# A state-space scan: second x projection in halves, a ring of C rows, a first row by fp32 matmuls, ten staged states, y added by VectorE

## The diff under test

The second x projection (for the row directions) is done in two halves, at the ends of runs 0 and 1, into one PSUM bank and an xdbl buffer of its own, for which four of the sixteen C row buffers are given up. C rows go round in a ring of 12. The first row is spread from xdbl by fp32 matmuls. State 13 is staged as well, save in runs 0 and 1. For the last three channel blocks TensorE no longer loads ysum into PSUM; VectorE adds PSUM and ysum at the end, and the skip's matmuls come in mid-run. The first dt·u is made in halves, and several events of the dt projections get other times.

```diff
+RING = 12
-TURNED = (0, 1, 3, 4, 6, 7, 9, 10, 12)
+TURNED = (0, 1, 3, 4, 6, 7, 9, 10, 12, 13)
-TURNED_STEPS = [i for i in range(1, STEPS1) if i % N in TURNED]
+TURNED_STEPS = [i for i in range(1, STEPS1) if i % N in TURNED and i not in (13, N + 13)]
 # scan_order
-        ev += [(u - 1.0, ("B", u)), ...
+        ev += [(u - 1.0 if u else -5.0, ("B", u)), ...
-        ev.append((N * run + N + 3.40, ("y", run // 2)))
+        if run < STEPS1 // N - 1:
+            ev.append((N * run + N + (3.40 if run < HALVES else 4.95), ("y", run // 2)))
-            ev.append((N * (run - 1) + n + 2.5 if run else -15.0, ("C", run, n)))
+            i = N * run + n
+            ev.append((i - RING + 2.5 if i >= RING else -15.0, ("C", run, n)))
         elif run == 1:
-            times = (-8.03, -5.0, 3.1, 6.1, 8.3)
+            times = (-5.1, -0.4, 3.1, 6.1, 8.3)
         else:
-            times = (ahead - 5.95 + 0.95 * late, ahead - 5.3 + 0.7 * late, ahead + 3.1, ahead + 6.1, ahead + 8.3)
+            times = (ahead - 4.97, ahead - 4.45, ahead + 3.1, ahead + 6.1, ahead + 8.3)
-        ev.append((-2.6 if run == 0 else at - (2.95 if run == HALVES - 2 else 3.9), ("dt", run)))
+        ev.append((-2.6 if run == 0 else at - 3.3, ("dt", run)))
-    ev += [(at - 4.95, ("x", 1, 0)), (at - 3.98, ("x", 1, 1)), (at - 3.9, ("xe", 1, 0)), (at - 3.3, ("xe", 1, 1)),
+    for hf in range(2):
+        ev += [(N * (hf + 1) - 5.9, ("x", 1, hf)), (N * (hf + 1) - 5.2, ("xe", 1, hf))]
-           (at + N - 5.97, ("xt", 1)), (at + N + 10.0, ("sk",))]
+           (at + N - 5.5, ("xt", 1)), (at + N + 10.0, ("sk",))]
...
-            return (4, 0)[run] if run < 2 else 6
+            return 4 if run < 2 else 6
 # TensorE
-                    pe.wait_ge(dt_in, 2 * HALVES)
+                    pe.wait_ge(st_sb, turned_before(N * (hf + 1)))
...
-                        mm = pe.matmul(ps[:, 6 + hf, :], wx[:, c, cols, :], rhs, start=c == 0, stop=c == NC - 1)
+                        mm = pe.matmul(ps[:, 7, :], wx[:, c, cols, :], rhs, start=c == 0, stop=c == NC - 1)
...
                     if i == 0:
+                        pe.wait_ge(xd_sb, 2)
+                        for hf in range(2):
+                            mm = pe.matmul(ps[:, hf, :], ident[0:N, 0:1].to_broadcast([N, P]), xdbl[0][0:N, hf * HALF:(hf + 1) * HALF],
+                                           start=True, stop=True)
+                        mm.then_inc(bb_ps, 1)
+                        keep_clock(2, 12)
+                        continue
...
-                        if run >= HALVES:
-                            pe.wait_ge(ys_ld[c], 16 * 4)
-                            for b in range(0, LB, 4):
-                                pe.matmul(ps[:, 4 + b // 4, :], ident[:, :], ysum[:, b:b + 4, c * P:(c + 1) * P],
-                                          start=True, stop=False, skip_group_check=True)
-                            pe.wait_ge(sk_sb, 1)
-                            for b in range(LB):
-                                pe.matmul(...)                     # the skip
+                    if run >= HALVES and run % 2 == 0 and n == N // 2:
+                        pe.wait_ge(sk_sb, 1)
+                        for b in range(LB):
+                            pe.matmul(...)                         # the skip
 # ScalarE
-                if kind == "y":
+                if kind == "y" and ev[1] < NC:
 # VectorE
+            def add_pairs(done):
+                c = done - NC
+                v.wait_ge(y_ps, 2 * N * (done + 1))
+                v.wait_ge(ys_ld[c], 16 * 4)
+                part = ysum[:, :, c * P:(c + 1) * P]
+                v.tensor_tensor(part, banks(4).rearrange("p (b c) -> p b c", b=LB), part, ALU.add).then_inc(y_sb, 1)
...
                 if kind == "t" and ev[1] == 0:
-                    v.wait_ge(dt_ln, 1)
-                    v.tensor_tensor(dt[:, 0, :], dt[:, 0, :], dtu[:, 0, :], ALU.add).then_inc(dt_sum, 1)
-                    v.drain()
-                    d_in, d_out = (a[:, 0, :].rearrange("p (w h) -> p w h", h=HH) for a in (dt, dtu))
-                    v.tensor_tensor(d_out, d_in, transposed(U[:, 0, :]), ALU.mult).then_inc(dt_sb, 1)
+                    for hf, half in enumerate((slice(0, HALF), slice(HALF, L))):
+                        v.wait_ge(dt_ln, hf + 1)
+                        ins = v.tensor_tensor(dt[:, 0, half], dt[:, 0, half], dtu[:, 0, half], ALU.add)
+                        ...
+                        ins = v.tensor_tensor(dtu[:, 0, half], dt[:, 0, half], by_column[:, 0, half], ALU.mult)
+                    ins.then_inc(dt_sb, 1)
+                if kind == "y" and ev[1] >= NC:
+                    add_pairs(ev[1])
...
                 if kind == "ln0":
-                    v.wait_ge(y_sb, NC + u + 1)
+                    if u == NC - 1:
+                        add_pairs(2 * NC - 1)
+                        v.drain()
```

More of the change, by code:

```diff
@@ L180, in scan_order @@
     for u in range(STEPS1):
-        ev += [(u - 1.0, ("B", u)), (u - 1.5 if u else -1.85, ("a", u)), (u + 0.90, ("s", u)),
+        ev += [(u - 1.0 if u else -5.0, ("B", u)), (u - 1.5 if u else -1.85, ("a", u)), (u + 0.90, ("s", u)),
                (u + 1.91, ("h", u)), (u + (4.05 if u and u % (2 * N) == 0 else 3.92), ("z", u))]
@@ L191, in scan_order @@
         for n in range(N):
-            ev.append((N * (run - 1) + n + 2.5 if run else -15.0, ("C", run, n)))
+            i = N * run + n
+            ev.append((i - RING + 2.5 if i >= RING else -15.0, ("C", run, n)))
     for run in range(STEPS1 // N):
         at, ahead = N * run, N * (run - 1)
-        late = run == HALVES
         if run == 0:
@@ L198, in scan_order @@
         elif run == 1:
-            times = (-8.03, -5.0, 3.1, 6.1, 8.3)
+            times = (-5.1, -0.4, 3.1, 6.1, 8.3)
         else:
-            times = (ahead - 5.95 + 0.95 * late, ahead - 5.3 + 0.7 * late, ahead + 3.1, ahead + 6.1, ahead + 8.3)
+            times = (ahead - 4.97, ahead - 4.45, ahead + 3.1, ahead + 6.1, ahead + 8.3)
         ev += [(when, (kind, run)) for kind, when in zip(("dx", "d", "e", "l", "t"), times)]
-        ev.append((-2.6 if run == 0 else at - (2.95 if run == HALVES - 2 else 3.9), ("dt", run)))
+        ev.append((-2.6 if run == 0 else at - 3.3, ("dt", run)))
     at = N * (HALVES - 2)
-    ev += [(at - 4.95, ("x", 1, 0)), (at - 3.98, ("x", 1, 1)), (at - 3.9, ("xe", 1, 0)), (at - 3.3, ("xe", 1, 1)),
-           (at - 1.6, ("cb", 1)), (at - 1.0, ("W", 1)), (at + 0.5, ("Bl", 2)), (at + 1.5, ("Bl", 3)),
-           (at + N - 5.97, ("xt", 1)), (at + N + 10.0, ("sk",))]
+    for hf in range(2):
+        ev += [(N * (hf + 1) - 5.9, ("x", 1, hf)), (N * (hf + 1) - 5.2, ("xe", 1, hf))]
+    ev += [(at - 1.6, ("cb", 1)), (at - 1.0, ("W", 1)), (at + 0.5, ("Bl", 2)), (at + 1.5, ("Bl", 3)),
+           (at + N - 5.5, ("xt", 1)), (at + N + 10.0, ("sk",))]
     return [e for _, e in sorted(ev, key=lambda pe: pe[0])]
@@ L346, in build @@
             chunks(reg(9 * K1, 3 * K1))
-        rows_c = [reg((12 + n) * K1, K1) for n in range(N)]
+        rows_c = [reg((12 + j) * K1, K1) for j in range(RING)]
         by_column = chunks(reg(12 * K1, 3 * K1))
@@ L352, in build @@
         state = [reg((32 + i) * K1, K1) for i in range(HELD)]
-        xdbl = reg(38 * K1, K1)
+        xdbl = [reg(38 * K1, K1), reg((12 + RING) * K1, K1)]
         bcut = reg16(39 * K1, 1536).rearrange("p (t l) -> p t l", t=TERMS)
@@ L451, in build @@
         b_ld = [sem(f"b_stack_loaded{k}") for k in range(K)]
-        c_ld = [sem(f"c_row_loaded{n}") for n in range(N)]
+        c_ld = [sem(f"c_row_loaded{j}") for j in range(RING)]
         bb_ps = sem("b_row_spread")
@@ L606, in _ @@
                     for k in range(2):
-                        sp.dma_start(t["c_scratch"][2 * pair + k], xdbl[64 * k + N:64 * k + 2 * N, :]).then_inc(c_st, 16)
+                        sp.dma_start(t["c_scratch"][2 * pair + k], xdbl[pair][64 * k + N:64 * k + 2 * N, :]).then_inc(c_st, 16)
                 if ev[0] == "Bl":
@@ L619, in _ @@
                         sp.wait_ge(c_st, 32 * (k // 2 + 1))
-                    if run:
-                        sp.wait_ge(hc_sb, N * (run - 1) + n + 1)
-                    sp.dma_start(rows_c[n], t["c_scratch"][k, n:n + 1, :].to_broadcast([P, L])).then_inc(c_ld[n], 16)
+                    i = N * run + n
+                    if i >= RING:
+                        sp.wait_ge(hc_sb, i - RING + 1)
+                    else:
+                        sp.wait_ge(dt_sb, 1)
+                    sp.dma_start(rows_c[i % RING], t["c_scratch"][k, n:n + 1, :].to_broadcast([P, L])).then_inc(c_ld[i % RING], 16)
                 if ev[0] == "keep":
@@ L833, in _ @@
                         pe.wait_ge(xt_sb, 2)
+                    if run == 1:
+                        pe.wait_ge(dt_in, 2)
                     for hf in range(2):
+                        if run in (2, 3) and hf == 1:
+                            pe.wait_ge(xd_sb, run + 1)
```

(60 more changed lines are left out.)

## What the kernel has to compute

```python
x = x + _L0_conv_ref(_gn(x), ...)          # attention
x = x + _L1_conv_ref(_gn(x), ...)          # the scan
x = x + _L2_conv_ref(_gn(x), L2_conv_offset)
x = x + _L3_conv_ref(_gn(x), ...)          # attention

def _L1_conv_ref(x, ...):
    xs = _cross_scan(x)                    # K = 4 directions
    x_dbl = jnp.einsum('bkdl,kcd->bkcl', xs, x_proj_weight)
    dts, Bs, Cs = (x_dbl[:, :, :R], x_dbl[:, :, R:R + N], x_dbl[:, :, R + N:])
    dts = jnp.einsum('bkrl,kdr->bkdl', dts, dt_projs_weight)
    dt = jax.nn.softplus(dts + dt_projs_bias[None, :, :, None])
    def step(h, inp):
        dtt, ut, bt, ct = inp
        dA = jnp.exp(dtt[..., None] * A)
        h = h * dA + (dtt * ut)[..., None] * bt[:, :, None, :]
        y = jnp.einsum('bkdn,bkn->bkd', h, ct)
        return (h, y)
    ...
    ys = ys + Ds.reshape(K, D)[None, :, :, None] * u
    y = _cross_merge(ys, H, W)             # sum of the four directions
    ...                                    # layer norm over channels, gelu
```

## The kernel as it stood

| | us |
|---|---|
| median of 3 runs | 1143.1 |
| lowest, highest | 1142.63, 1144.02 |
| the profiled execution's own time | 1145.39 |
| its span, slowest core | 1143.6 |

### Its profile

The page is one execution under the profiler, slowest core; times in us unless marked ns, Lnnn a source line. Parts: engine busy times, 40 slices in busy tenths (PEclk is TensorE's granted clock), DMA queues, the critical chain, the costliest instruction groups (busy, mean ns, idle before and its releaser), DMA issues.

```text
span 1143.6 us, 15170 instructions; the slowest of 8 cores (1133.0 to 1143.6 us)
## 1 busy us (share of the span) xinstructions
PE 952.9 (83%) x5559; PEld 567.0 (50%) x5585; DVE 858.3 (75%) x785; ACT 714.6 (62%) x1386; POOL 677.6 (59%) x306
## 2 busy tenths in 40 slices
PE   5798799988999678877779778787788777889998
PEld 3344222222233456665557556566566556754444
DVE  3365666888783599999999998998998997841412
ACT  0232367756862498899878988889899781204310
POOL 2475055554830079999979897997998994000000
PEclk9898999999999879999999998999998998989999
DMA  6598300000000199566577655755656503100001
GB/s 181 144 259 189 82 1 1 5 1 1 26 1 1 46 290 319 175 223 199 169 200 213 214 170 171 229 179 174 188 169 215 163 24 141 72 1 1 1 0 56
DMA packets 64872, 139.83 MB, mean 122 GB/s; under 512 B 15081, under 2 KB 29433, under 8 KB 64669
## 3 DMA queue, kind: packets, MB, share of 16 engines
q1 hardware_dynamic: 64797, 138.84, 40.5%
HBM read 123.91 MB, written 14.91 MB: 121 GB/s over the span
## 4 chain that ended last, share of the span: by engine, by line
PE 51%; DVE 21%; DVEq 9%; issue 8%; ACT 4%; DMA 3%; POOL 1%; SPq 1%; POOLq 0%; ACTq 0%
DVE R L1569 13%; DVEq L1565 8%; PE ps L896 7%; PE ps L749 7%; PE ps L673 4%; PE ps L679 4%; PE ps L870 3%; PE ps L737 3%; PE ps L736 3%; PE ps L984 3%; PE ps L721 2%; PE ps L668 2%; DVE nmx L1449 2%; DMA qk_scratch<-R 2%; PE ps L786 1%
## 5 line engine op out<-in xcount | busy, mean ns | idle before, releaser
L1317 POOL TENSOR_TENSOR R<-R 128x1024 f32<-128x1024 f32 x192 | 448.7, 2370 | 74.8 <-DVE R L1569 74.6
L1569 DVE TENSOR_TENSOR_SCAN R<-R,ps 128x1024 f32<-128x1024 f32 x192 | 428.3, 2273 | 22.6 <-PE ps L679 8.8
L1173 ACT ACTIVATE R<-R,negA 128x1024 f32<-128x1024 f32 x192 | 225.6, 1200 | 36.3 <-DVE R L1569 35.0
L1153 ACT ACTIVATE R<-ps,R 128x128 f32<-128x128 f32 x856 | 234.4, 409 | 16.1 <-PE ps L679 16.1
L679 PE MATMUL ps<-ident,R 128*128 128x128 f32 x1056 | 153.3, 292 | 101.3 <-DVE R L1569 83.6
L896 PE MATMUL ps<-ident,R 128*128 128x128 f32 x1536 | 211.0, 283 | 4.8 <-POOL R L1317 4.8
L679 PEld LDWEIGHTS ps<-ident,R 128*128 128x128 f32 x1056 | 124.2, 149 | 134.5 <-DVE R L1569 103.4
L896 PEld LDWEIGHTS ps<-ident,R 128*128 128x128 f32 x1536 | 184.3, 147 | 10.5 <-POOL R L1317 6.7
L1292 POOL TENSOR_TENSOR R<-R 128x1024 f32<-128x1024 f32 x45 | 114.0, 2533 | 107.6 <-ACT R L1092 104.6
L1068 ACT ACTIVATE R<-ps 128x1024 f32<-128x1024 f32 x96 | 95.8, 1023 | 64.5 <-PE ps L737 62.9
L1449 DVE TENSOR_REDUCE nmx<-ps 128x1 f32<-128x512 f32 x128 | 85.1, 686 | 39.2 <-PE ps L721 35.7
(11 more groups left out here) (201 smaller groups left out, 1063.3 us busy)
## 6 DMA issues: line engine op xcount, KB each, us to landing
R<-c_scratch SPq DMA_DIRECT2D x192, 512.0 KB, 4.8
R<-qk_scratch SPq DMA_DIRECT2D x36, 256.0 KB, 5.9
qk_scratch<-R SPq DMA_DIRECT2D x6, 768.0 KB, 8.9
shift_scratch<-R SPq DMA_DIRECT2D x1, 3840.0 KB, 19.9
R<-shift_scratch SPq DMA_DIRECT2D x1, 3840.0 KB, 14.5
R<-in_w_qkvo SPq DMA_DIRECT2D x2, 1152.0 KB, 14.1
R<-in_x SPq DMA_DIRECT2D x3, 512.0 KB, 5.3
b_scratch<-R SPq DMA_DIRECT2D x2, 768.0 KB, 4.1
```

Of the source, the lines that this page charges most:

```text
L1153: ins = act.activation(staged[at % STAGED][:, b * P:(b + 1) * P], ps[:, 6 + b // 4, (b % 4) * P:(b % 4 + 1) * P], ACT.Copy, scale=b_turned ...
L1173: act.activation(decay[i % DECAYS], dt[:, i // N % 3, :], ACT.Exp, scale=negA[:, col:col + 1]).then_inc(a_sb, 1)
L1317: pool.tensor_tensor(state[i % HELD], state[i % HELD], rows_c[n], ALU.mult).then_inc(hc_sb, 1)
L1569: v.tensor_tensor_scan(h, a, b, 0.0, ALU.mult, ALU.add).then_inc(h_sb, 1)
```

## Forecast, written ahead of the run

The prediction took VectorE to set the scan's pace, 44.2 us a run, with ScalarE close behind at 38.5. Gains of 6, 8, 1 and 1 us make 16, less 2 for new waits: 1129 us, range 1119 to 1139.

## Timing with the edit

New time over old: 0.9929, so faster.

| | before | after |
|---|---|---|
| median, us | 1143.56 (4 runs) | 1135.62 (4 runs) |
| ratio after / before | | 0.9929, 95% interval 0.9913 to 0.9945 |
| span of the slowest core in the profiled execution, us | 1143.6 | 1134.3 |
| mean of the eight cores' spans there, us | 1136.4 | 1130.5 |
| DVE busy, us | 858.3 | 854.5 |

The kernel is 7.9 us faster by its medians. The mean core gained 5.9 us in the two profiled executions; the rest of the slowest core's 9.3 us is a smaller spread between cores.

A forecast was written before the change was run, and what follows sets the result against it.

The forecast's parts named there:

- The tenth staged state: In the ten runs after the first two: ten products leave VectorE, 12 us, ScalarE gains 22 us; half counted, 6 us.
- y on VectorE: Where second-pair runs begin a channel block: three scan idles of 3.43 us relieved, 10 us, less two additions; 8 us.
- The second x projection: Fourth run: VectorE's 2.5 us wait behind it goes, some returns at the ends of two runs; 1 us net.
- The start: First product's 5.5 us wait for a row through memory goes, but ScalarE's rows, decays and second softplus follow; 1 us.
- New waits at the ends of runs: At the ends of runs, new waits were expected; 2 us taken off the summed gain.
- The way to the other side: ScalarE becomes the limit, PSUM bank exchange later: ten runs lose 2 us each, about 1153 us; chance of slower 0.10.

The follow-up runs named there:

- run 4: Not a follow-up: the fifth of the scan's twelve stretches of 16 steps; 44.9 us in the kernel before, 46.0 us after the change.
- run 3: Not a follow-up: the fourth of the scan's twelve 16-step stretches, holding the split of the second xdbl; 52.0 us before the change, 51.7 us after.
- run 1: Not a follow-up: the second of the scan's twelve stretches of 16 steps; 44.6 us in the kernel before, 45.5 us after the change.
- run 0: Not a follow-up: the first of the scan's twelve stretches of 16 steps; 52.7 us when the changed kernel was measured once more.

## Afterwards

### Why the prediction was right in direction, and counted its gain in the wrong places

The forecast was 1129 us, 14 us faster, with 1119 to 1139 as its range. The time is 1135.6 us, in the range, and the gain is 7.9 us. The main cause of the measured gain is the tenth staged state: the otherwise changed kernel with nine staged states took 1138.0 us, the change 1130.5 us and the kernel before 1135.5 us, by the mean span of four undisturbed cores. So the tenth state brings 7.5 us, and the rest of the change together costs 2.5 us. That the time fell inside the range is in part luck, as 8 of the forecast 14 us were to come from a step that gave nothing.

- **The tenth staged state, forecast 6 us, measured 7.5 us.** It was said that ten products of VectorE go, 12 us, and that ScalarE, nearly level with VectorE, eats half. The products went (85 to 75). That ScalarE eats a part is not what the traces show: in the undisturbed runs 5, 7 and 9 VectorE waits nowhere for more than 0.16 us, and each fell from 44.0 to 43.0 us, less than one product of 1.21 us but more than half of it. Against the kernel with nine staged states, runs 5 to 11 gained 7.4 us together and runs 2 to 4 only 0.7 us, and there run 4 is 1.5 us longer. So the size came out near the forecast for another reason than the one given.
- **y on VectorE, forecast 8 us, measured nothing. This is the step that failed most.** The prediction took the idle 3.43 us of one scan early in a block for the price of TensorE's fp32 loading, counted it three times, and took only the additions off. Waits of that sum were there: 10.8 us before at the three places in the mean of the eight cores, 4.0 us after. But with the loading put back in the changed kernel, the three runs that start blocks took 138.4 us together, against 138.8 us with the change, and the kernel was no slower (1128.5 against 1130.5 us). The waits saved, 9.7 less 4.3 us between these two kernels, came back as 2.4 us of additions and 3.7 us of waits for a late staged row near the ends of two of the runs. And 3.43 us was no fixed price: where TensorE's granted clock stayed at 1.00, the loads took 1.98 us and the scan waited 1.78 us; at 0.57 it was 3.31 and 3.43 us. With the change TensorE waits for VectorE's addition instead (2.69 us in one place), its clock is at 0.50 behind that, and the turned row for the next scan lies behind the y turns in its order of work, so the scan idles 2.45 us again. That the lower clock comes from the wait, and why the late rows wait near the run ends with y on VectorE only, was not isolated.
- **The second x projection, forecast 1 us, gave nothing in its run.** The waits behind it did go, but the split of xdbl behind them, four instructions on VectorE, grew from 4.4 us (5.9 on two cores) to between 6.5 and 8.5 us, and run 3 stayed at 51.7 us (52.0 before), although it has a product less. Formerly the wait for the projection let GpSimd finish its backlog; now GpSimd is busy, and on one core VectorE's cast took 5.09 us where 0.69 us is its time undisturbed, on most others cast and subtraction took 2.8 and 3.2 us. With the split left out, run 3 was 6.8 us shorter and run 4 1.7 us longer, so the split costs 5.1 us over the two for 4.3 us of work. Put seven steps earlier it took 10.8 us, so no backlog is needed, only GpSimd at work beside it. The Trainium skill, page "SBUF — State Buffer", section "Who interferes with whom", says that a copy or cast in a two-port mode, or a VectorE instruction with two SBUF inputs against a GpSimd instruction that reads SBUF, contends for ports that both engines share, and that the later one blocks. The trace agrees: casts and subtractions from SBUF were stretched up to 5.09 and 3.71 us, while scans and products with an operand in PSUM kept 2.29 and 1.23 us at most beside the same GpSimd work.
- **The start, forecast 1 us faster, was 2.8 us slower** (66.9 to 69.7 us from the normalization to run 1), although VectorE's first scan began 17.1 us after the normalization and not 22.0. That the first product's wait of 5.5 us pays little because ScalarE's chain follows was foreseen, and the softplus in it was named; its 2.3 us was not added to the sum. The fourth scan came 0.7 us later than before, and the rest was lost further on in run 0. With that softplus back ahead of the chain the stage took 66.8 us and the kernel 3.4 us less.
- **New waits at the ends of runs, forecast 2 us.** They came, and larger: waits of VectorE in the last six steps of the runs rose from 5.5 to 11.5 us in the mean of the eight cores. Near the ends of five runs the scan waits 0.3 to 1.95 us at a time for a late staged row, 8.5 us in all on the slowest core; in run 3 that row is turned behind the next run's dt projection (1.98 us). With nine staged states the same steps still wait 9.7 us, mostly for products, against 12.3 us with ten (four undisturbed cores), so they account for at most 2.6 of the 4.5 us by which the tenth state stays behind its products' 12.
- **The way to the other side**, ScalarE as the limit with 2 us lost in each run, did not come: the undisturbed runs are shorter, 43.0 us against 44.0.

### What to carry to other kernels

An idle time is not the price of the instruction that stands before it: look at the same place on other cores, at the granted clock there, and at what the replacement makes the releasing engine wait for. Before work is moved to where nothing waits, see whether a second engine was using that wait to catch up; here GpSimd was, and a split of 4.4 us came to 6.5 to 8.5 us. A start that gains nearly 5 us on one engine gains nothing if another engine's chain sets the fourth step: place side work into that chain's idle time.

### What the runs showed of the hardware that was not expected

Where TensorE loads ysum, the wait of the scan behind it has three sizes, over 48 places (three runs on each of the eight cores, in the kernel before and in the changed kernel with the loading put back). It was 1.8 us in the 14 places where TensorE's granted clock stayed at 1.00, 3.4 to 3.5 us in the 20 where it was at 0.50 for a stretch, and 4.7 to 5.0 us in the 14 where it was at 0.50 for a stretch twice as long. With y added by VectorE all 32 places of runs 8 and 10, in two traces of the change, had the lower clock for the longer stretch.

A VectorE cast from SBUF to SBUF that takes 0.69 us undisturbed took 5.09 us beside GpSimd's back-to-back multiplications of 2.33 us each (16.28 / 7). As the profile draws them, one of them ended at about 580.5 us, 2.2 us after the cast was issued, yet the cast ended only 0.54 us behind the whole row of them; so it seems that a waiting cast can be passed over by the next GpSimd instruction. That was seen on one core of eight; on the others the cast ended some 0.55 us behind the multiplication that ran when it began. It works in the other direction too: where the four such instructions of VectorE stood beside them, two GpSimd instructions that take 2.37 us took 2.80 and 3.32 us.
